# Statistics one batch sooner and normalisation in the third head, in the second attention of a two-layer cross-attention model

## The chip, the core and the metric

One core of a Trainium2 chip. The metric is the device time of one execution in microseconds (us); lower is better. The kernel works in fp32; large products are made of three products of rounded parts (fp32r), so that TensorE has three matmuls for one.
## What is computed

32 batches of 100 rows of width 256 (`x`), and for each batch a context of 361 rows (`ctx`). The stage that the change is in is the second attention, 8 heads of width 64:

```python
x = x + attention0(layernorm(x), ctx)                  # 16 heads
x = x + experts0(layernorm(x))                         # one of 8 experts for each row
x = x + attention1(layernorm(x), ctx)                  # 8 heads: the stage of the change
x = x + experts1(layernorm(x))                         # 8 of 32 experts and a shared one

def attention1(x, context):
    q, k, v = heads(x @ Wq), heads(context @ Wk), heads(context @ Wv)
    attn = softmax(q @ k.T * 64 ** -0.5)
    return (attn @ v).reshape(n, 512) @ Wo + bo

def layernorm(x):
    return (x - mean(x)) / sqrt(var(x) + 1e-5)
```

The rows of the experts' result `y` lie sorted by expert in memory, so the second attention first fetches a batch's rows back by index and adds them, scaled by `alpha`, to `x`.

## The kernel before

`attention1_block` writes out one instruction list for each engine by hand. All five lists walk the same order: for each turn b from -4 to 32, for each head h from 0 to 7, n = 8 b + h. A turn b does, side by side, work for several batches. The engines meet only by semaphores (a `wait_ge` stands in the engine's own queue, so that everything behind it waits too).

What stands for one head in each list:

- TensorE (lines 1180 to 1204): scores(n) (L1088), then, in heads 0 to 3 of even turns, a quarter of the q projection of two batches (L1110); in head 5 the two transposes of the normalised rows of batch b + 4 (L1101); then the transposes of the probabilities of head n - 3 (L1118), the weighted sums of two heads in odd heads (L1132), the key projection of batch b + 1 in heads 0 to 3 and its value projection in heads 5 to 7 (both L61), and `project_out` of batch b - 1 in head 4 (L1157). `project_out` waits for the third `k_lower` of batch b + 1 (line 1155).
- VectorE (lines 977 to 1007): the row maximum of head n (L905), `k_lower` (L962) in heads 1 to 4, the reciprocal of the row sum of head n - 1 (L913), the copy of the transposed probabilities of head n - 3 (L919), in heads 0 to 3 of even turns a copy of q (L955), and then, for batch b + 4: `combine` (L923: x + alpha y) in head 0, `statistics` (L928) in head 1, `deviation` (L934 and L936: mean, variance + eps) in head 2, `layer_norm` (L942) in head 4 and `copy_normed` (L947) in head 5.
- GpSimd (lines 878 to 892): the normalise of head n - 1 (L865: probabilities times the reciprocal row sum), `split_q` of batch b + 1 in head 1 (L844, two halves), `gather` of batch b + 6 in head 2 (L851), in head 3 `invert_deviation` of batch b + 4 (L860: (var + eps) to the power -0.5) and `add_bo` of batch b - 1 (L869), and the split of the context of batch b + 2 in head 5 (L827).
- ScalarE (lines 1061 to 1075): the exponentials (L1028), the high parts of keys, q and context.
- SyncE: loads of the context and the copies between partitions that stack keys and swap q.

So normalised rows go, for one batch within one turn: `deviation` on VectorE (head 2), `invert_deviation` on GpSimd (head 3, behind head 2's normalise), `layer_norm` on VectorE (head 4), the transposes on TensorE (head 5). The buffers `mv`, `var`, `rstd` and `xn` are two deep and `y` three deep.

The rows that `split_q` waits for (lines 839 to 841) are those of the two batches whose gathers may still be under way.

Of the kernel before, what the change touches and what calls it, by code (L numbers as in the profile page):

```python
# [709 lines left out]
def attention1_block(nc, x, ident, stats, alpha, slot, ys_dram, ctx_dram, wq_dram, wk_dram, wv_dram, wo_dram, bo_dram):  # L710
# [5 lines left out]
    with ExitStack() as ctx:  # L716
# [50 lines left out]
        def exists(b):  # L767
            return 0 <= b < NB
# [51 lines left out]
        @block.gpsimd  # L820
        def _(pool):
            for j in two:
                nc.gpsimd.memset(ql[j][:, :, :].bitcast(F32), 0.0).then_inc(cleared, 1)

            def split_ctx(b):
                pool.wait_ge(ctx_high, b + 1)
                nc.gpsimd.tensor_tensor(ctx_s[b % 2][1][:, :, :], ctx_t[b % 2][:, :, :],  # L827
                                        ctx_s[b % 2][0][:, :, :].bitcast(F32), ALU.subtract).then_inc(ctx_low, 1)

            def split_w(w_s, n):  # L830
                pool.wait_ge(w_high, n + 1)
                nc.gpsimd.tensor_tensor(w_s[1][:, :, :], w_raw[:, :, :], w_s[0][:, :, :].bitcast(F32),
                                        ALU.subtract).then_inc(w_low, 1)

            def split_q(b):
                pool.wait_ge(q_high, 4 * b + 2)
                if b >= 2:
                    pool.wait_ge(s_done, (b - 1) * H)
                for y_b in (b + 3, b + 4):
                    if exists(y_b):  # L840
                        pool.wait_ge(gathered[y_b % 3], 16 * (y_b // 3 + 1))
                for j in two:
                    rows = slice(64 * j, 64 * j + 64)
                    nc.gpsimd.tensor_tensor(halves(ql[b % 2])[rows, :, j, :], q_t[b // 2 % 2][rows, :, of_batch(b)],  # L844
                                            halves(qh[b % 2])[rows, :, j, :].bitcast(F32), ALU.subtract).then_inc(q_low, 1)
                    pool.wait_ge(q_low, 2 * b + j + 1)

            def gather(b):
                if b >= 3:
                    pool.wait_ge(combined, b - 2)  # L850
                nc.gpsimd.indirect_dma_start(  # L851
                    out=y[b % 3][:, :], out_offset=None, in_=ys_dram,
                    in_offset=bass.IndirectOffsetOnAxis(ap=slot[:, b:b + 1], axis=0),
                    bounds_check=SLOTS - 1).then_inc(gathered[b % 3], 16)

            def invert_deviation(b):
                pool.wait_ge(var_ready, b + 1)
                if b >= 2:
                    pool.wait_ge(xn_ready, b - 1)
                nc.gpsimd.tensor_tensor(rstd[b % 2][:, :], var[b % 2][:, :], minus_half[:, :], ALU.pow).then_inc(rstd_ready, 1)  # L860

            def normalise(n):
                b, h = n // H, n % H
                pool.wait_ge(inv_ready, n + 1)
                nc.gpsimd.tensor_scalar(prob[n % 6][:, 0:NK], prob[n % 6][:, 0:NK], row_inv[:, b % 2, h:h + 1], None,  # L865
                                        ALU.mult).then_inc(n_ready, 1)

            def add_bo(b):
                nc.gpsimd.tensor_tensor(x[:, b, :], x[:, b, :], bo[:, :], ALU.add).then_inc(xb_ready, 1)  # L869

            gather(0)
            gather(1)
            nc.gpsimd.memset(minus_half[:, :], -0.5).then_inc(halves_set, 1)
            pool.wait_ge(halves_set, 1)
            split_w(wk_s, 0)
            split_w(wv_s, 1)
            pool.wait_ge(loaded, 48)
            for b in range(-4, NB + 1):
                for h in range(H):
                    n = b * H + h  # L880
                    if head_exists(n - 1):
                        normalise(n - 1)
                    if h == 1 and exists(b + 1):
                        split_q(b + 1)
                    if h == 2 and exists(b + 6):
                        gather(b + 6)
                    if h == 3 and exists(b + 4):
                        invert_deviation(b + 4)
                    if h == 3 and exists(b - 1):
                        add_bo(b - 1)  # L890
                    if h == 5 and exists(b + 2):
                        split_ctx(b + 2)

        @block.vector
        def _(dve):
# [25 lines left out]
            def combine(b):  # L921
                dve.wait_ge(gathered[b % 3], 16 * (b // 3 + 1))
                nc.vector.scalar_tensor_tensor(x[:, b, :], y[b % 3][:, :], alpha[:, b:b + 1], x[:, b, :], ALU.mult,  # L923
                                               ALU.add).then_inc(combined, 1)
# [49 lines left out]
                dve.wait_ge(xb_ready, b + 1)  # L974
                nc.vector.tensor_tensor(x[:, b, :], ps_x[0][0:S, 0:D], x[:, b, :], ALU.add).then_inc(x_ready, 1)

            for b in range(-4, NB + 1):
                for h in range(H):
                    n = b * H + h
                    if head_exists(n):  # L980
                        reduce(n)
                    if h == 0 and exists(b):
                        evacuate_v(b, 2)
                    if 1 <= h <= NCH and exists(b + 1):
                        k_lower(b + 1, h - 1)
                    if head_exists(n - 1):
                        invert(n - 1)
                    if head_exists(n - T_LAG):
                        copy_transposed(n - T_LAG)
                    bank = ps_p[(n - T_LAG) % 2]  # L990
                    if h < NCH and group_exists(b):
                        copy_q(b // 2 + 1, h, bank)
                    if exists(b + 4):
                        if h == 0:
                            combine(b + 4)
                        if h == 1:
                            statistics(b + 4)
                        if h == 2:
                            deviation(b + 4)
                        if h == 4:  # L1000
                            layer_norm(b + 4)
                        if h == 5:
                            copy_normed(b + 4, bank)
                    if h == 5 and exists(b - 1):
                        add_out(b - 1)
                    if h >= 6 and exists(b + 1):
                        evacuate_v(b + 1, h - 6)

        @block.scalar
        def _(act):  # L1010
# [47 lines left out]
            split_w(wk_s, wk_loaded)  # L1058
            act.wait_ge(cleared, CLEARED)
            split_w(wv_s, wv_loaded)  # L1060
            for b in range(-4, NB + 1):
                for h in range(H):
                    n = b * H + h
                    if 1 <= h <= NCH and exists(b + 1):
                        k_upper(b + 1, h - 1)
                    if head_exists(n):
                        probs(n)
                    if h == 0 and exists(b + 1):
                        own_q(b + 1)
                    if h == 3 and exists(b - 1):  # L1070
                        copy_out(b - 1)
                    if h == 4 and exists(b + 2):
                        split_ctx(b + 2)
                    if h in (5, 6) and exists(b + 1):
                        swapped_q(b + 1, h - 5)

        @block.tensor
        def _(pe):
# [98 lines left out]
            pe.wait_ge(cleared, CLEARED)  # L1177
            pe.wait_ge(loaded, 48)
            pe.wait_ge(w_low, 2)
            for b in range(-4, NB + 1):  # L1180
                for h in range(H):
                    n = b * H + h
                    if head_exists(n):
                        scores(n)
                    bank = ps_p[(n - T_LAG) % 2]
                    bank_free(min(n - T_LAG, NB * H - 1))
                    if h < NCH and group_exists(b):
                        project_q(b // 2 + 1, h, bank)
                    if h in (4, 5) and group_exists(b):
                        pe.wait_ge(qp_ready, NCH * (b // 2 + 1) + h - 1)  # L1190
                    if h == 5 and exists(b + 4):
                        transpose_normed(b + 4, bank)
                    if h == 7 and exists(b + 4):
                        pe.wait_ge(xt_ready, b + 5)
                    if head_exists(n - T_LAG):
                        transpose(n - T_LAG)
                    if h % 2 == 1 and head_exists(n - PV_LAG):
                        weighted(n - PV_LAG)
                    if h < NCH and exists(b + 1):
                        project_k(b + 1, h)  # L1200
                    if h == 4 and exists(b - 1):
                        project_out(b - 1)
                    if h >= 5 and exists(b + 1):
                        project_v(b + 1, h - 5)
# [947 lines left out]
```

## Time and profile before

| | us |
|---|---|
| median of 3 runs | 2761.9 (2761.42 to 2762.02) |
| the profiled execution, its own time | 2767.59 |
| its span | 2765.9 |
| mean granted clock over the span | 0.928 |
| TensorE busy (matmuls) | 2392.1, 86% of the span |
| VectorE, ScalarE, GpSimd busy | 1702.3, 1162.9, 1390.2 |

The page shows one execution. The second attention lies between 1060 and 1790 us of the span; its first scores (L1088) start at 1105.63. A turn is named here by its b, and its stretch goes from the start of the scores of its head 0 to that of the next turn's: turn 0 starts at 1105.63, turn 1 at 1128.64, turn 3 at 1170.75, turn 18 at 1494.30, turn 27 at 1688.42. A wait is shown in square brackets behind the instruction that waited, with what released it. From turn 28 on no batch is left to normalise, from turn 26 on none to gather.

### The profile page before, as it was taken

The page shows a single profiled execution, that of the slowest core. Times are in us where ns is not written, and L with a number is a line of the kernel's source. Part 1 is how long each engine was busy: PE and PEld are TensorE (multiplying, and loading weights), DVE is VectorE, ACT ScalarE, POOL GpSimd, SP SyncE. Part 2 cuts the span into 40 slices and gives each one's busy share as a digit, 9 for nine tenths or more (in the row PEclk, how much of TensorE's full clock was granted, in tenths as well). Part 3 has the DMA queues.
Part 4 walks back from the last instruction along what each step waited for, and adds up shares of the span by engine and source line. Part 5 has one row for each costly group of instructions (what it writes and reads, how often), then busy time and mean ns, then how long its engine had stood idle before and what let it go on. Part 6 is the DMA issues. An engine that isn't in the chain of part 4 may idle for free. (4 is left out here: it accounts for less than half of the span.)

```text
span 2765.9 us, 52487 instructions
## 1 busy us (share of the span) xinstructions
PE 2392.1 (86%) x18157; PEld 2116.1 (77%) x18157; DVE 1702.3 (62%) x3875; ACT 1162.9 (42%) x2307; POOL 1390.2 (50%) x1255
## 2 busy tenths in 40 slices
PE   3399999997088885999999999746999999999999
PEld 2278888887088884777878778645999999999998
DVE  6477777776366773666666666435555555555555
ACT  1055555554066662555555555422333333333333
POOL 2444454543556674677777776522343333333433
PEclk9699999996599997999999999857999999999999
DMA  3355554541255453222222222220000000000001
GB/s 100 107 116 118 115 121 111 117 100 78 97 197 187 175 178 93 62 68 73 63 68 64 67 72 59 52 70 23 18 13 15 17 11 17 17 11 17 17 11 48
DMA packets 142805, 205.11 MB, mean 74 GB/s; under 512 B 43236, under 2 KB 123948, under 8 KB 137004
## 3 DMA queue, kind: packets, MB, share of 16 engines
q1 hardware_dynamic: 123116, 167.00, 22.0%
q0 software_dynamic: 19520, 35.91, 4.6%
q8 instruction: 100, 1.64, 0.2%
q14 instruction: 69, 0.57, 0.1%
HBM read 109.76 MB, written 26.87 MB: 49 GB/s over the span
## 5 line engine op out<-in xcount | busy, mean ns | idle before, releaser
L1969 POOL TENSOR_TENSOR e_hid_s<-e_hid,e_hid_s 128x512 fp32r<-128x512 f32 (+1 forms) x231 | 271.5, 1175 | 537.7 <-ACT e_hid_s L2029 537.7
L865 POOL TENSOR_SCALAR a_prob<-a_prob,a_row_inv 100x361 f32<-100x361 f32 x256 | 310.2, 1213 | 180.1 <-DVE a_row_inv L913 175.4
L1998 DVE TENSOR_TENSOR e_hid<-e_sg,e_ps_u 128x512 f32<-128x512 f32 (+1 forms) x231 | 145.6, 630 | 385.8 <-ACT e_sg L2022 320.7
L61 PE MATMUL e_ps_g<-all_x_s,e_w_s 128*128 128x512 f32 (+1 forms) x1386 | 325.5, 370 | 31.0 <-POOL e_w_s L1961 31.0
L1982 DVE SCALAR_TENSOR_TENSOR all_acc<-e_ps_d,e_wt,all_acc 128x256 f32<-128x256 f32 x825 | 343.0, 475 | 1.2 <-PE e_ps_d L61 1.2
L61 PEld LDWEIGHTS e_ps_d<-e_w_s,e_hid_s 128*128 128x128 f32 x2475 | 325.3, 190 | 12.2 <-POOL e_hid_s L1969 2.0
L61 PE MATMUL e_ps_d<-e_w_s,e_hid_s 128*128 128x256 f32 x2475 | 332.6, 282 | 1.4 <-POOL e_hid_s L1969 1.4
L61 PE MATMUL e_ps_u<-all_x_s,e_w_s 128*128 128x512 f32 (+1 forms) x1386 | 321.0, 367 | 0.0
L436 DVE TENSOR_REDUCE a_neg_max<-a_ps_e 100x1 f32<-100x361 f32 x512 | 248.0, 526 | 71.8 <-PE a_ps_e L619 70.9
L61 PEld LDWEIGHTS e_ps_g<-all_x_s,e_w_s 128*128 128x128 f32 x1386 | 241.2, 190 | 54.4 <-POOL e_w_s L1961 31.1
L61 PEld LDWEIGHTS e_ps_u<-all_x_s,e_w_s 128*128 128x128 f32 x1386 | 253.9, 188 | 31.8
L2029 ACT CAST e_hid_s<-e_hid 128x512 fp32r<-128x512 f32 (+1 forms) x231 | 132.9, 575 | 339.6 <-DVE e_hid L1998 225.7
L61 PE MATMUL a_ps_x<-a_wv_s,a_ctx_s 128*128 128x256 f32 (+3 forms) x1152 | 259.2, 363 | 6.4 <-DVE a_o_row L465 6.4
L1028 ACT ACTIVATE a_prob<-a_ps_s,a_neg_max 100x361 f32<-100x361 f32 x256 | 144.2, 563 | 266.7 <-DVE a_neg_max L905 257.2
L61 PE MATMUL a_ps_x<-a_ctx_s,a_wk_s 128*128 128x362 f32 x1152 | 243.8, 349 | 6.4 <-POOL a_wv_s L393 2.1
L905 DVE TENSOR_REDUCE a_neg_max<-a_ps_s 100x1 f32<-100x361 f32 x256 | 135.6, 530 | 180.5 <-PE a_ps_s L1088 179.3
L2022 ACT ACTIVATE e_sg<-e_ps_g 128x512 f32<-128x512 f32 (+1 forms) x231 | 127.7, 553 | 243.0 <-PE e_ps_g L61 243.0
L61 PEld LDWEIGHTS a_ps_x<-a_wv_s,a_ctx_s 128*128 128x128 f32 (+1 forms) x1152 | 183.7, 191 | 44.4 <-DVE a_o_row L465 13.8
L61 PEld LDWEIGHTS a_ps_x<-a_ctx_s,a_wk_s 128*128 128x128 f32 x1152 | 193.1, 195 | 25.3 <-DVE all_x L471 10.0
L521 ACT ACTIVATE a_prob_t<-a_ps_g 128x600 f32<-128x600 f32 x256 | 170.1, 665 | 48.6 <-PE a_ps_g L609 48.5
L1258 POOL TENSOR_TENSOR w_w_s<-w_w,w_w_s 128x1024 fp32r<-128x1024 f32 x74 | 175.0, 2402 | 23.6 <-ACT w_w_s L1252 23.2
L373 POOL DMA_DIRECT2D a_qs<-a_mt x128 | 66.1, 521 | 221.8 <-ACT a_mt L515 221.6
(220 smaller groups left out, 4530.4 us busy)
## 6 DMA issues: line engine op xcount, KB each, us to landing
w_w<-in_w SPq DMA_DIRECT2D x40, 1024.0 KB, 6.9
a_ks<-a_kl SPq DMA_DIRECT2D x256, 90.5 KB
a_ks<-a_kt_s SPq DMA_DIRECT2D x256, 90.2 KB, 3.0
e_w<-in_we SPq DMA_DIRECT2D x33, 384.0 KB, 3.0
a_ctx<-in_ctx POOLq DMA_DIRECT2D x32, 361.0 KB, 3.5
a_ks<-a_kt_s POOLq DMA_DIRECT2D x128, 90.2 KB, 2.9
a_ctx<-in_ctx SPq DMA_DIRECT2D x32, 361.0 KB, 3.3
a_qs<-q_parts SPq DMA_DIRECT2D x96, 100.0 KB, 4.1
```

The source lines that it names most:

```text
L61: ins = nc.tensor.matmul(out, x, y, start=first and n == 0, stop=last and n == len(parts) - 1)
L436: nc.vector.tensor_reduce(neg_max[:, b % 2, h:h + 1], ps_e[n % 2][0:S, 0:NK], AX.X, ALU.max, negate=True).then_inc(max_ready, 1)
L521: nc.scalar.activation(prob_t[n % 4][:, :], ps_g[n % 2][:, G_AT:G_AT + GW], ACT.Exp).then_inc(p_ready, 1)
L865: nc.gpsimd.tensor_scalar(prob[n % 6][:, 0:NK], prob[n % 6][:, 0:NK], row_inv[:, b % 2, h:h + 1], None, ALU.mult).then_inc(n_ready, 1)
L905: nc.vector.tensor_reduce(neg_max[:, b % 2, h:h + 1], ps_s[n % 3][0:S, 0:NK], AX.X, ALU.max, negate=True).then_inc(max_ready, 1)
L1028: nc.scalar.activation(prob[n % 6][:, 0:NK], ps_s[n % 3][0:S, 0:NK], ACT.Exp, bias=neg_max[:, b % 2, h:h + 1], accum_out=row_sum[:, b % 2, ...
L1258: tensor_tensor(low, w, high.bitcast(F32), ALU.subtract).then_inc(self.w_low, 1)
L1969: nc.gpsimd.tensor_tensor(hid_s[q][1][:, 0:cols], hid[q][:, 0:cols], hid_s[q][0][:, 0:cols].bitcast(F32), ALU.subtract).then_inc(hid_low, 1)
L1982: nc.vector.scalar_tensor_tensor(acc[:, t, :], ps_d[k][:, 0:D], wt[p][:, t:t + 1], acc[:, t, :], ALU.mult, ALU.add).then_inc(acc_ready, 1)
L1998: nc.vector.tensor_tensor(hid[q][:, 0:cols], sg[q][:, 0:cols], ps_u[q][:, 0:cols], ALU.mult).then_inc(hid_ready, 1)
L2022: nc.scalar.activation(sg[q][:, 0:cols], ps_g[q][:, 0:cols], ACT.Silu).then_inc(s_ready, 1)
L2029: nc.scalar.copy(hid_s[q][0][:, 0:cols], hid[q][:, 0:cols]).then_inc(hid_high, 1)
```

## The change

All five loops start one turn earlier (-5). Gather, its wait in `split_q`, `combine`, `statistics`, `deviation` and `invert_deviation` are for one batch further than before: a batch passes through them one turn sooner. `deviation` moves from head 2 to head 3 and `invert_deviation` from head 3 to head 4. `layer_norm` stays with batch b + 4 and moves from head 4 to head 2; `copy_normed` and TensorE's transposes stay in head 5. No instruction is added or removed.

```diff
@@ split_q, GpSimd
-                for y_b in (b + 3, b + 4):
+                for y_b in (b + 4, b + 5):
@@ GpSimd's loop
-            for b in range(-4, NB + 1):
+            for b in range(-5, NB + 1):
...
-                    if h == 2 and exists(b + 6):
-                        gather(b + 6)
-                    if h == 3 and exists(b + 4):
-                        invert_deviation(b + 4)
+                    if h == 2 and exists(b + 7):
+                        gather(b + 7)
+                    if h == 4 and exists(b + 5):
+                        invert_deviation(b + 5)
                     if h == 3 and exists(b - 1):
                         add_bo(b - 1)
@@ VectorE's loop
-            for b in range(-4, NB + 1):
+            for b in range(-5, NB + 1):
...
+                    if exists(b + 5):
+                        if h == 0:
+                            combine(b + 5)
+                        if h == 1:
+                            statistics(b + 5)
+                        if h == 3:
+                            deviation(b + 5)
                     if exists(b + 4):
-                        if h == 0:
-                            combine(b + 4)
-                        if h == 1:
-                            statistics(b + 4)
                         if h == 2:
-                            deviation(b + 4)
-                        if h == 4:
                             layer_norm(b + 4)
                         if h == 5:
                             copy_normed(b + 4, bank)
@@ the loops of ScalarE and TensorE
-            for b in range(-4, NB + 1):
+            for b in range(-5, NB + 1):
```

## Rows read from the trace of the kernel before

**Rows 1.** Waits of the second attention: us in total, times, longest.

```profile
DVE a_xn L942 <- POOL a_rstd L860: 27.4, 15, 1.9
PE a_ps_p L1101 <- DVE a_xn L942: 26.9, 14, 3.2
```

**Rows 2.** The 13 odd turns 1 to 25 as stretches, and their sum: us, busy us, PEclk.

```profile
1128.64:1149.53 20.89, 18.70 (x141) 15.60 (x140) 14.05 (x38) 11.13 (x26) 16.03 (x14) 1.00 0.28 70
1170.75:1193.17 22.42, 20.23 (x141) 16.77 (x140) 14.05 (x38) 11.12 (x26) 16.02 (x14) 0.92 0.26 65
...
sum 284.02, PE 255.57 PEld 211.92 DVE 182.70 ACT 144.59 POOL 208.32; mean PE 19.66 PEld 16.30 DVE 14.05 ACT 11.12 POOL 16.02
```

**Rows 3.** Stretches: turn 0, turn 27, the slow clock within turn 3.

```profile
1105.63:1128.64 23.01, 19.55 (x117) 16.85 (x115) 13.17 (x37) 10.82 (x25) 13.84 (x12) 0.85 0.25 62
1688.42:1707.54 19.12, 18.71 (x141) 15.60 (x140) 13.81 (x38) 11.11 (x26) 14.51 (x13) 1.00 0.28 70
1185.55:1188.97 3.42, 3.42 (x12) 2.71 (x12) 0.57 (x2) 0.04 (x1) 2.29 (x2) 0.50 0.01 2
```

**Rows 4.** GpSimd's timeline in turn 3: start, us, engine, line, operation, out<-in [idle before].

```profile
1176.14 2.16 POOL L844 TENSOR_TENSOR a_ql<-a_q_t,a_qh 64x400 fp32r<-64x400 f32 x2
1178.40 1.19 POOL L865 TENSOR_SCALAR a_prob<-a_prob,a_row_inv 100x361 f32<-100x361 f32 x1
1179.78 1.16 POOL L851 DMA_INDIRECT a_y<-sorted_out,all_slot  x1 [0.19 <-issue]
1180.99 1.22 POOL L865 TENSOR_SCALAR a_prob<-a_prob,a_row_inv 100x361 f32<-100x361 f32 x1
1182.17 0.58 POOL L860 TENSOR_TENSOR a_rstd<-a_var,a_minus_half 100x1 f32<-100x1 f32 x1
1182.72 0.71 POOL L869 TENSOR_TENSOR all_x<-all_x,a_bo 100x256 f32<-100x256 f32 x1
1183.42 1.56 POOL L865 TENSOR_SCALAR a_prob<-a_prob,a_row_inv 100x361 f32<-100x361 f32 x1
```

**Rows 5.** VectorE's timeline in turn 3.

```profile
1176.45 0.45 DVE L919 COPY a_prob_t<-a_ps_p 128x300 f32<-128x300 f32 x1
...
1177.53 0.53 DVE L962 TENSOR_TENSOR a_kl<-a_ps_x,a_ks 128x362 fp32r<-128x362 f32 x1
...
1179.40 0.53 DVE L905 TENSOR_REDUCE a_neg_max<-a_ps_s 100x1 f32<-100x361 f32 x1 [0.91 <-PE a_ps_s L1088]
...
1182.78 1.14 DVE L942 TENSOR_SCALAR a_xn<-all_x,a_mv,a_rstd 100x256 f32<-100x256 f32 x1 [1.93 <-POOL a_rstd L860]
```

**Rows 6.** TensorE's timeline in turn 3.

```profile
1179.74 0.45 PE L1118 MATMUL a_ps_p<-all_ident,a_prob 100*128 100x100 f32 x3 [0.37 <-POOL a_prob L865]
1180.02 1.89 PE L1157 MATMUL a_ps_x<-a_wo,a_o_t 128*100 128x256 f32 x8
...
1184.07 0.36 PE L1101 MATMUL a_ps_p<-all_ident,a_xn 100*128 100x100 f32 x2 [1.82 <-DVE a_xn L942]
```

**Rows 7.** Timelines of VectorE, GpSimd (twice) and TensorE in turn 18, an even one.

```profile
1506.98 0.68 DVE L942 TENSOR_SCALAR a_xn<-all_x,a_mv,a_rstd 100x256 f32<-100x256 f32 x1
...
1506.97 1.19 POOL L865 TENSOR_SCALAR a_prob<-a_prob,a_row_inv 100x361 f32<-100x361 f32 x1
...
1501.94 1.19 POOL L865 TENSOR_SCALAR a_prob<-a_prob,a_row_inv 100x361 f32<-100x361 f32 x1
...
1505.43 0.42 PE L1118 MATMUL a_ps_p<-all_ident,a_prob 100*128 100x100 f32 x3
```

**Rows 8.** TensorE's timeline before turn 0 and in it.

```profile
1090.10 0.57 PE L1101 MATMUL a_ps_p<-all_ident,a_xn 100*128 100x100 f32 x2 [2.64 <-DVE a_xn L942]
...
1099.66 0.39 PE L1101 MATMUL a_ps_p<-all_ident,a_xn 100*128 100x100 f32 x2 [1.75 <-DVE a_xn L942]
...
1118.64 0.57 PE L1101 MATMUL a_ps_p<-all_ident,a_xn 100*128 100x100 f32 x2 [3.21 <-DVE a_xn L942]
```

**Rows 9.** GpSimd's timeline in turn 0.

```profile
1115.94 1.20 POOL L865 TENSOR_SCALAR a_prob<-a_prob,a_row_inv 100x361 f32<-100x361 f32 x1
```

More of the change, by code:

```diff
@@ L1179, in _ @@
             pe.wait_ge(w_low, 2)
-            for b in range(-4, NB + 1):
+            for b in range(-5, NB + 1):
                 for h in range(H):
```

## The prediction

> **What bounds the kernel now.** I read the waits first. In the second attention (1105 to 1785 us) TensorE's largest wait is for the normalised rows `a_xn`: 26.9 us in 14 waits, and VectorE waits before that operation for `a_rstd`, 27.4 us in 15 [rows 1]. So the chain is GpSimd's power (L860), VectorE's normalisation (L942), TensorE's transposes (L1101).
>
> Then the stretches, one for each turn of the batch loop, from one batch's first scores to the next batch's. Even turns project q for two batches and show no such wait (turn 18's L942 has none before it [rows 7]). The 13 odd turns from 1 to 25 sum to 284.02 us with TensorE busy 255.57; 5 of them take 20.9 us, as the first, and 8 take 22.4 to 22.5, as the second [rows 2]. The second kind has a stretch of half clock: from 1185.55 to 1188.97 the granted clock is 0.50, the 1.2 GHz level, and it follows the idle before 1184.07 [rows 3, 6]. Turn 27 is the same work except that no row is left to gather (GpSimd 14.51 us in place of 16.02), so its reciprocal deviation comes early; it takes 19.12 us at full clock, TensorE busy for 18.71 of them [rows 3]. It shows an odd turn without the wait: 1.77 us less than 20.89, nearly the whole 1.82 us wait [rows 6], and 3.3 less than 22.42.
>
> Last the order inside an odd turn, the one from 1170.75. GpSimd works with pauses of 0.2 us at most from 1176.14: the two halves of split_q, head 1's normalise, the gather, head 2's normalise (to 1182.21), and only then L860, add_bo and head 3's normalise [rows 4]. VectorE has nothing else to do after 1180.85 and stands before L942 for 1.93 us [rows 5]. TensorE, with head 5's scores done at 1182.25, stands until 1184.07 [rows 6].
>
> **Part 1: L942 to head 2, with the statistics a turn sooner.** L860 for a batch is now issued in the turn before, in head 4, some 15 us ahead of its reader. VectorE does not wait, and `a_xn` is ready before TensorE comes to L1101 in head 5. What is late next is the transposes of head 2's probabilities (L1118), which stand right behind L1101 and need head 2's normalise. That ends at 1182.21, and TensorE arrives at 1182.25: the margin is thin, but the two transposes of L1101 (0.36 us) lie between. After that GpSimd has add_bo (0.71) and head 3's normalise (1.2), done by 1184.1 to 1184.5, while TensorE has its transposes, a weighted sum, a V projection and head 6's scores first. In turn 27, in that same order, no further wait of size came [rows 3]. GpSimd has 16.0 us of work in a turn of 19.5 and does not become the bound. An odd turn is worth 19.12 plus what part 2 adds.
>
> **Part 2: where L942 falls.** In the odd turn VectorE is free for it at 1176.90 [rows 5], and there GpSimd is in split_q's first half [rows 4]. The trace of before shows two prices. Beside add_bo, a tensor-tensor operation of GpSimd, L942 took 1.14 us and the normalise queued behind took 1.56 in place of 1.19 to 1.22: GpSimd lost 0.36 [rows 4, 5]. Beside a normalise it took 0.68 and GpSimd nothing (1.19) [rows 7]. So GpSimd's price is between 0 and 0.36 us; I take 0.36, as split_q is a tensor-tensor operation too. Before, the price fell behind head 2's normalise, where nobody waited. Now it falls ahead of head 1's, and TensorE already waits 0.37 us for that one in head 4 of odd turns [rows 6]: all 0.36 is TensorE's. Head 2's normalise and TensorE's arrival in head 5 then shift together. An odd turn becomes 19.48 us.
>
> The Trainium skill weighs in here ("SBUF — State Buffer", section "Who interferes with whom"): whoever of VectorE in a two-port mode and GpSimd issues first has the shared ports for the whole instruction and the other fully blocks. The rows of add_bo agree; the row beside the normalise does not, as neither stood still for the other's length. By the page the sum is the one below; by the normalise row it would be 5 us better (14 times 0.36).
>
> VectorE's own delay: L942 is 0.68 to 1.14 us, the deviation that leaves head 2 is 0.36, so the work of head 3 starts 0.3 to 0.8 us later. In odd turns VectorE has 0.91 us of idle before the next reduction [rows 5]. Head 3's k_lower, done at 1178.06 [rows 5], is what project_out waits for, and that starts at 1180.02 [rows 6]: 1.96 us of cover. If that were gone, each further us would be TensorE's. In even turns the normalise of head 1 runs from 1501.94 to 1503.13 and TensorE transposes it at 1505.43 [rows 7], so 0.36 us there is hidden by 2.3. I cost the even turns at nothing.
>
> **Part 3: deviation to head 3, power to head 4, gather and its wait one batch further.** Same instructions, same number, so no engine gets more work. The gather stays in head 2 and split_q still asks for rows gathered a turn earlier. L860 (0.58 us) moves behind add_bo and head 3's normalise, and these come 0.58 us sooner. SyncE's queue is not touched. Zero.
>
> **Part 4: the ends.** Turn 0: TensorE arrives at 1115.43 and waits 3.21 us [rows 8]. Head 2's normalise ends at 1117.14 [rows 9], so the transposes of probabilities start then and not at the end of L1101, 1118.64 + 0.57: I take 2.1 us of gain. The upper bound adds the clock that this turn lost, 23.01 x (1 - 0.85) = 3.4 [rows 3]: 5.5. Start: the one turn more holds only batch 0's statistics and a gather. Waits of 2.64 and 1.75 us for `a_xn` stand at 1090.10 and 1099.66 [rows 8], so 0 to 4.4 us could go; but the key projection behind them also waits for the split of the context on GpSimd, and the values for the keys, so I take 0.8, near the lower end. Turn 27 had no wait and now pays 0.36.
>
> **The sum.** Odd turns 1 to 25: 284.02 - 13 x 19.48 = 30.8. Turn 0: 2.1. Start: 0.8. Turn 27: -0.36. Together 33.3 us. The profiled execution took 2767.6 us (span 2765.9), so it becomes 2734.3; the median of the runs, 2761.9, is 5.7 below the profiled execution, and the same saving gives **2728.6**. Of the 33.3, 12.2 us are the half-clock stretches (8 times 22.42 - 20.89).
>
> **The rivals.** A measurement of this kernel can tell about 0.2%, 5.5 us, from no change.
>
> A, the sum as it stands: 2728.6, with its own range 2722 to 2735.
>
> B, the half-clock stretches stay. Five odd turns had the same 1.82 us idle and kept the full clock, so the idle alone does not decide, and some idle of 0.7 us remains. Against it: turn 27, with 0.41 us of idle, kept the full clock [rows 3]. Gain 33.3 - 12.2 = 21.1: 2740.8.
>
> C, no price for GpSimd and all of turn 0: 284.02 - 13 x 19.12 = 35.5, plus 5.5 and 0.8, gives 41.8: 2720.1. For it the row beside the normalise.
>
> D, the wait only changes its name: head 2's normalise comes so late that TensorE stands before L1118 as long as it stood before L1101. This needs GpSimd to lose 1.8 us between split_q and head 2's normalise; the largest loss in the rows is 0.36. About 2760.
>
> E, slower. L942 in head 2 does not get in between GpSimd's instructions, which follow each other with 0.2 us or less between. It stands through split_q, head 1's normalise and the gather, to 1180.94 [rows 4], and ends at 1181.35, 4.2 us late. From 1.96 us on TensorE waits in project_out: 2.2 us in each odd turn and by the like count some 0.5 in each even one, 14 x 2.7 = 38 against the 33 saved: 2767. For it: L942 stood a whole add_bo [rows 5]. Against: it got in before the very next instruction.
>
> That the change does not do what it says is excluded by the order in the code: every wait for `a_rstd` then names a value produced a turn before.
>
> **How the numbers follow.** A 0.60, B 0.16, C 0.14, D 0.05, E 0.05. The time is A's, 2728.6. The range 2719 to 2743 takes in A, B and C with a little for the spread of the run, and leaves D and E out, 1 in 10. Faster by over 0.2%: A, B, C, 0.90. Within 0.2%: D, 0.05. Slower: E, 0.05.
>
> **What would show it.** The wait of L1101 for `a_xn` is gone from TensorE's waits; L942 has no wait for `a_rstd` and takes about 0.7 to 1.1 us beside split_q; odd turns are all alike, 19.1 to 19.6 us, even ones 21.2; the wait of L1118 for L865 in odd turns grows from 0.37 to about 0.7; no stretch of granted clock 0.50 between turns 1 and 31. The prediction is wrong if odd turns stay above 20 us, if even turns grow (VectorE's head 3 then has no cover), or if a wait of L1157 for `a_kl` appears.

## The result, and the profile after

| | before | after |
|---|---|---|
| median | 2761.66 us (4 runs, 2759.94 to 2762.02) | 2718.98 us (4 runs, 2715.38 to 2720.56) |
| ratio | | 0.9845, 95% interval 0.9828 to 0.9862 |
| the profiled execution (span) | 2767.59 (2765.9) | 2715.38 (2713.6) |
| scores of turn 0 to the last scores | 669.97 | 625.55 |

The changed kernel is 42.7 us faster by the medians; a second measurement (e7, below) has 2711.93 against 2764.10, ratio 0.9813 (0.9800 to 0.9827). The forecast was 2728.6, with 2719 to 2743 around it: the direction and the mechanism came as foretold, the saving was 42.7 where 33.3 was forecast, and the time lies just outside the range, by 0.02 us in the first measurement and by 7 in the second.

The two profiled executions differ by more, 52.2 us: 44.4 of it in the loop, 4.1 between the stage's first load and its first scores, 2.4 between the last scores and the end of the stage, where before fell into half clock and after did not, and 1.9 us ahead of the stage, where nothing was changed; behind the stage the changed kernel took 0.6 us more. The last three are not counted as the change's. The profiled execution of before lies 5.9 us above its median and that of after 3.6 below its own, so 9.5 of the 52.2 us are not in the medians.

TensorE's waits in the second attention of the changed kernel (in total, times, longest):

```profile
PE a_ps_p L1119 <- POOL a_prob L865: 9.0, 21, 1.6
PE a_ps_v L1133 <- DVE a_prob_t L919: 1.5, 2, 0.8
PE a_ps_x L1158 <- ACT a_o_t L1057: 0.7, 1, 0.7
```

The wait of the transposes for `a_xn` (L1102 here, L1101 before), 26.9 us in [rows 1], is gone from turn 0 on. The waits for head 1's normalised probabilities remain.

The 13 odd turns from 1 to 25 as stretches, with their sum (us, busy us of each engine with instructions, clock, DMA), in place of [rows 2]:

```profile
1118.66:1137.63 18.97, 18.60 (x142) 15.72 (x141) 13.34 (x38) 11.12 (x26) 15.50 (x14) 1.00 0.28 65
1158.64:1177.59 18.95, 18.59 (x142) 15.71 (x141) 13.35 (x38) 11.13 (x26) 15.49 (x14) 1.00 0.27 64
...
sum 246.41, PE 241.67 PEld 204.22 DVE 173.62 ACT 144.66 POOL 200.41; mean PE 18.59 PEld 15.71 DVE 13.36 ACT 11.13 POOL 15.42
```

All odd turns are alike now, 18.90 to 18.97 us at full clock. Before they were of two kinds, 20.9 and 22.4, and the sum was 284.02, so it is now 37.6 us less. Turn 0, turn 4 (even), turn 27 and the whole loop, in place of [rows 3]:

```profile
1099.65:1118.66 19.01, 17.18 (x116) 15.09 (x115) 13.10 (x37) 10.81 (x25) 13.83 (x12) 1.00 0.36 92
1177.59:1198.61 21.02, 21.02 (x157) 18.44 (x156) 14.48 (x42) 11.32 (x26) 16.01 (x15) 1.00 0.32 80
1638.28:1657.16 18.88, 18.52 (x142) 15.68 (x140) 12.54 (x34) 11.21 (x26) 13.94 (x12) 1.00 0.30 71
1099.65:1725.20 625.55, 616.74 (x4613) 530.92 (x4612) 430.68 (x1231) 351.20 (x817) 482.26 (x428) 1.00 0.29 69
```

The kernel before, for the even turn and the loop, which do not stand among the rows read ahead:

```profile
1193.17:1214.40 21.23, 21.21 (x157) 18.36 (x156) 14.85 (x42) 11.32 (x26) 15.70 (x14) 1.00 0.28 68
1105.63:1775.60 669.97, 635.49 (x4613) 539.21 (x4612) 445.59 (x1236) 351.04 (x817) 486.85 (x430) 0.97 0.26 64
```

Turn 0 is 4.0 us shorter and even turns 0.21 us each; no stretch of half clock is left in the loop of this execution (clock 1.00 against 0.97). Turn 3 as GpSimd, VectorE and TensorE went through it, in place of [rows 4], [rows 5] and [rows 6]:

```profile
1164.02 2.15 POOL L844 TENSOR_TENSOR a_ql<-a_q_t,a_qh 64x400 fp32r<-64x400 f32 x2
1166.27 1.19 POOL L865 TENSOR_SCALAR a_prob<-a_prob,a_row_inv 100x361 f32<-100x361 f32 x1
...
1168.88 1.22 POOL L865 TENSOR_SCALAR a_prob<-a_prob,a_row_inv 100x361 f32<-100x361 f32 x1
```

```profile
1164.70 0.52 DVE L942 TENSOR_SCALAR a_xn<-all_x,a_mv,a_rstd 100x256 f32<-100x256 f32 x1
1165.14 0.52 DVE L905 TENSOR_REDUCE a_neg_max<-a_ps_s 100x1 f32<-100x361 f32 x1
...
1167.29 0.54 DVE L905 TENSOR_REDUCE a_neg_max<-a_ps_s 100x1 f32<-100x361 f32 x1 [0.48 <-PE a_ps_s L1089]
```

```profile
1167.61 0.45 PE L1119 MATMUL a_ps_p<-all_ident,a_prob 100*128 100x100 f32 x3 [0.36 <-POOL a_prob L865]
...
1169.96 0.34 PE L1102 MATMUL a_ps_p<-all_ident,a_xn 100*128 100x100 f32 x2
1170.15 0.48 PE L1119 MATMUL a_ps_p<-all_ident,a_prob 100*128 100x100 f32 x3
```

L942 starts at 1164.70, within split_q's first half, without a wait, takes 0.52 us, and split_q's two halves take the same 2.15 us as before. TensorE goes from the scores to the transposes of `a_xn` at 1169.96 and on to the probabilities at 1170.15 without idle, though head 2's normalise ended only at 1168.88 + 1.22 = 1170.10.

### The profile page after: what moved, and what is told of

It is laid out like the page before. It is cut to its first block and busy times, and to the rows that moved or that the text cites. A ratio compares the mean times of both kernels' runs of the same rounds, so it can differ in the third digit from the quotient of the medians.

```text
span 2713.6 us, 52486 instructions
## 1 busy us (share of the span) xinstructions
PE 2370.4 (87%) x18157; PEld 2106.7 (78%) x18157; DVE 1686.4 (62%) x3875; ACT 1163.0 (43%) x2307; POOL 1388.2 (51%) x1255
## 3 DMA queue, kind: packets, MB, share of 16 engines
q1 hardware_dynamic: 123116, 167.00, 22.4%
## 5 line engine op out<-in xcount | busy, mean ns | idle before, releaser
L61 PE MATMUL a_ps_x<-a_wv_s,a_ctx_s 128*128 128x256 f32 (+3 forms) x1152 | 246.8, 351 | 7.7 <-DVE a_o_row L465 6.5
L61 PEld LDWEIGHTS a_ps_x<-a_wv_s,a_ctx_s 128*128 128x128 f32 (+1 forms) x1152 | 175.9, 184 | 43.2 <-DVE a_o_row L465 13.8
```

The source lines that it names most:

```text
L61: ins = nc.tensor.matmul(out, x, y, start=first and n == 0, stop=last and n == len(parts) - 1)
```

## The experiments

The theory: TensorE stood before L1101 because L860 stood behind the gather and head 2's normalise in GpSimd's queue; once L860 is out of that order the whole wait goes, and the half clock with it. Against it: the place of L942 in head 2 brings the saving or costs a part of it; GpSimd is the bound, so that the wait takes another name; the half clock stays. All runs are compared with the kernel before on the same chip; e1 to e4 share one chip, e5 to e8 another.

**e1: layer_norm back in head 4** (changed kernel)

```diff
-                        if h == 2:
+                        if h == 4:
                             layer_norm(b + 4)
```

> The changed kernel with layer_norm back in head 4; only the statistics and the power stay one turn sooner. Theory (the saving is the power no longer standing in front of the normalisation within its turn): L942 then follows head 4's copy at once, 10.1 us into an odd turn, ends before TensorE's arrival at 11.5, and the wait is gone: odd turns 18.96 to 19.1 us, even ones 21.0 to 21.2, no half clock between turns 1 and 31, within 5 us of the changed kernel (2719 to 2724). Rival (the place in head 2 brings the saving): odd turns near 20.9, over 2750.

Measured: 2724.39 us, ratio 0.9855 (0.9834 to 0.9877). Even turns 21.06, no half clock from turn 1 on, and no wait for `a_xn` from turn 1 on. Ten of the twelve odd turns from 1 to 23 took 19.31 to 19.34 us, but turns 9 and 13 took 18.98. The stretches of turns 3 and 13, then head 2's normalise on GpSimd in each, then L942 in each:

```profile
1164.28:1183.61 19.33, 18.76 (x142) 15.70 (x140) 13.79 (x38) 11.13 (x26) 15.86 (x14) 1.00 0.27 62
1365.88:1384.87 18.99, 18.60 (x142) 15.70 (x141) 13.39 (x38) 11.12 (x26) 15.52 (x14) 1.00 0.28 67
```

```profile
1174.54 1.57 POOL L865 TENSOR_SCALAR a_prob<-a_prob,a_row_inv 100x361 f32<-100x361 f32 x1
...
1376.15 1.22 POOL L865 TENSOR_SCALAR a_prob<-a_prob,a_row_inv 100x361 f32<-100x361 f32 x1
```

```profile
1174.29 0.75 DVE L942 TENSOR_SCALAR a_xn<-all_x,a_mv,a_rstd 100x256 f32<-100x256 f32 x1
...
1375.89 0.41 DVE L942 TENSOR_SCALAR a_xn<-all_x,a_mv,a_rstd 100x256 f32<-100x256 f32 x1
```

L942 starts 0.25 us ahead of the normalise in turn 3 and 0.26 in turn 13. In turn 3 it takes 0.75 us and the normalise 1.57; in turn 13 they take 0.41 and 1.22, as if alone. The turns differ by 0.34 us, about what the normalise lost. So the statistics one turn sooner bring nearly all of the saving, the place in head 2 the rest. And the price that the prediction put on the odd turns exists, 0.35 us on GpSimd and as much on TensorE, but here and not in head 2. The two turns that escaped it, 9 and 13, are those with the greatest distance between the two starts (0.257 and 0.262 us; the other ten have 0.20 to 0.25); whether that is the reason no run tests.

**e4: only the gather moved** (kernel before)

```diff
-                    if h == 2 and exists(b + 6):
+                    if h == 6 and exists(b + 6):
                         gather(b + 6)
```

> The kernel before with one edit: the gather moves from head 2 to head 6, so that all turns are like turn 27 on GpSimd. Theory: L860 starts 1.4 us sooner, at 10.0 us; odd turns 19.12, even ones 21.06, no half clock: 284.0 - 13 x 19.12 = 35.5 and 13 x 0.16 = 2.1 give about 2724. Rival (turn 27 was short for another reason, as the missing combine on VectorE): odd turns stay above 20.5, above 2745.

Measured: 2718.95 us, ratio 0.9847 (0.9830 to 0.9863), the changed kernel's own ratio. Turns 3 and 4:

```profile
1156.26:1175.38 19.12, 18.70 (x141) 15.59 (x140) 13.82 (x38) 11.13 (x26) 15.74 (x15) 1.00 0.31 76
1175.38:1196.45 21.07, 21.07 (x157) 18.34 (x156) 14.59 (x42) 11.31 (x26) 15.70 (x15) 1.00 0.28 68
```

19.12 us, as turn 27 of [rows 3]; the reading of that turn was right. One DMA's issue out of the way of L860 does nearly as much as all of the change: the profiled loop took 630.31 us, 625.55 and 627.29 (e7) with the change, and 669.97 before.

VectorE and GpSimd in turn 3:

```profile
1166.84 0.81 DVE L942 TENSOR_SCALAR a_xn<-all_x,a_mv,a_rstd 100x256 f32<-100x256 f32 x1 [0.48 <-POOL a_rstd L860]
...
1166.77 0.72 POOL L869 TENSOR_TENSOR all_x<-all_x,a_bo 100x256 f32<-100x256 f32 x1
1167.48 1.25 POOL L865 TENSOR_SCALAR a_prob<-a_prob,a_row_inv 100x361 f32<-100x361 f32 x1
```

L942 starts 0.07 us behind the start of add_bo, as it does in [rows 4, 5], but takes 0.81 us for 1.14, and the normalise behind add_bo takes 1.25 us for 1.56.

**e3: only the power moved, ahead of head 2's normalise** (kernel before)

```diff
+                    if h == 3 and exists(b + 4):
+                        invert_deviation(b + 4)
                     if head_exists(n - 1):
                         normalise(n - 1)
...
-                    if h == 3 and exists(b + 4):
-                        invert_deviation(b + 4)
```

> The kernel before with one edit: in head 3 GpSimd does the power (L860) ahead of head 2's normalise. Theory (L942 waits for L860, and that only for its place in GpSimd's queue): L860 starts at 10.2 us into the turn, L942 ends near 11.5, and head 2's normalise ends at 12.0, 0.2 us after TensorE wants it: the wait of 1.82 becomes 0 to 0.4, odd turns 19.1 to 19.5, no half clock: 2722 to 2732. Rival (the wait only changes its name: GpSimd is the bound and TensorE stands before L1118 as long): odd turns 20.5 or more, above 2745.

Measured: 2732.30 us, ratio 0.9888 (0.9866 to 0.9910); odd turns 19.89, 0.4 us over the range of the theory, without half clock. The wait left from turn 1 on (in total, times, longest), and turn 3 on GpSimd and on VectorE:

```profile
PE a_ps_p L1101 <- DVE a_xn L942: 10.6, 13, 0.8
```

```profile
1172.54 0.59 POOL L860 TENSOR_TENSOR a_rstd<-a_var,a_minus_half 100x1 f32<-100x1 f32 x1
1173.11 1.22 POOL L865 TENSOR_SCALAR a_prob<-a_prob,a_row_inv 100x361 f32<-100x361 f32 x1
...
1173.16 1.31 DVE L942 TENSOR_SCALAR a_xn<-all_x,a_mv,a_rstd 100x256 f32<-100x256 f32 x1 [0.75 <-POOL a_rstd L860]
```

L860 came 1.2 us sooner into the turn, as foretold. What was not: L942, started 0.05 us behind the normalise, stood for all of it and ended 0.15 us after it (1.31 us), so TensorE still waited 0.8. The order in GpSimd's queue is the cause of the wait; L942's own length decides how much of it is left. Turn 0 kept a longer wait, and no half clock came with it (the turn on TensorE, and its stretch with the clock):

```profile
1113.60 0.36 PE L1101 MATMUL a_ps_p<-all_ident,a_xn 100*128 100x100 f32 x2 [2.34 <-DVE a_xn L942]
```

```profile
1101.43:1121.19 19.76, 17.17 (x117) 14.99 (x115) 13.48 (x37) 10.83 (x25) 13.99 (x12) 1.00 0.32 81
```

**e5: a wait put back** (changed kernel)

```diff
-                        if h == 2:
+                        if h == 4:
+                            if exists(b - 1):
+                                dve.wait_ge(xb_ready, b)
                             layer_norm(b + 4)
```

> The changed kernel with layer_norm in head 4 and one wait put ahead of it: for this turn's add_bo on GpSimd (L869), which ends 0.7 us after head 2's normalise. It puts back a wait of TensorE between the old 1.82 us and none. Theory (the half clock comes with the long idle alone, not with where it stands): L942 ends near 12.6 us into an odd turn, TensorE waits 1.1 to 1.4 us, odd turns take 20.1 to 20.4 us and none or at most 3 of 13 has a stretch of half clock; even turns 21.0 to 21.2; near 2735. Rival (any wait of over 1 us there halves the clock as often as before, 8 in 13): odd turns of two kinds, 20.3 and 21.8; near 2745.

Measured: 2741.30 us, ratio 0.9920 (0.9904 to 0.9935), between the theory's 2735 and the rival's 2745. The wait (1.24 us of it in turn 0), and the stretches of turns 3 and 5:

```profile
PE a_ps_p L1104 <- DVE a_xn L942: 19.1, 13, 1.5
```

```profile
1160.47:1181.03 20.56, 18.71 (x141) 15.58 (x140) 13.69 (x38) 11.12 (x26) 15.68 (x14) 1.00 0.28 71
1202.10:1224.19 22.09, 20.23 (x142) 16.76 (x141) 13.68 (x38) 11.12 (x26) 15.67 (x14) 0.92 0.26 66
```

TensorE waited 1.49 us in each odd turn from 1 to 23, a bit more than expected; 11 of these 12 turns took 20.6 us at full clock and one, turn 5, 22.09 with a stretch of half clock. With the old 1.82 us it was 8 of 13, with 0.81 (e3) none. In the odd turns the stretches thus became rarer with a shorter idle. But its length alone does not decide: in turn 0 a wait of 2.34 us (e3) brought no half clock, while a stretch of it followed waits of 1.73 us (e4), 1.58 (e6, e7, e8) and 1.24 (e1), and none followed the same 1.58 in the changed kernel's first profile nor the same 1.24 here. Which wait is followed by a stretch, these runs don't show.

L942 and the normalise beside it, in turn 3:

```profile
1172.65 0.65 DVE L942 TENSOR_SCALAR a_xn<-all_x,a_mv,a_rstd 100x256 f32<-100x256 f32 x1 [2.09 <-POOL all_x L869]
...
1172.59 1.19 POOL L865 TENSOR_SCALAR a_prob<-a_prob,a_row_inv 100x361 f32<-100x361 f32 x1
```

L942 starts 0.06 us behind the normalise here and 0.05 in e3. Here it takes 0.65 us, there 1.31.

**e6: L942 twice** (changed kernel)

```diff
+                nc.vector.tensor_scalar(spare[b % 2][:, :], x[:, b, :], mv[b % 2][:, 0:1], rstd[b % 2][:, :],
+                                        ALU.subtract, ALU.mult)
```

> The changed kernel with L942 issued twice in head 2, the second time into a spare tile that nobody reads. The second stands beside split_q's second half and beside the start of head 1's normalise. Theory (GpSimd pays only if VectorE's operation runs when GpSimd's next instruction starts, and then up to 0.36 us, which in an odd turn is TensorE's): head 1's normalise takes up to 1.55 in place of 1.19 and odd turns 18.96 to 19.32; at most 5 us over the changed kernel; even turns stay at 21.01, as VectorE's cover of 1.9 us there holds. Rival (VectorE has no room in heads 2 and 3): even turns grow too and the kernel is over 10 us slower than the changed one.

Measured: 2717.94 us, ratio 0.9826 (0.9810 to 0.9841), beside 0.9813 for the changed kernel on the same chip: no difference that can be told. Turn 3 on VectorE, then on GpSimd:

```profile
1167.95 0.52 DVE L943 TENSOR_SCALAR a_xn<-all_x,a_mv,a_rstd 100x256 f32<-100x256 f32 x1
1168.39 1.19 DVE L945 TENSOR_SCALAR a_spare<-all_x,a_mv,a_rstd 100x256 f32<-100x256 f32 x1
```

```profile
1167.27 2.15 POOL L845 TENSOR_TENSOR a_ql<-a_q_t,a_qh 64x400 fp32r<-64x400 f32 x2
1169.53 1.20 POOL L866 TENSOR_SCALAR a_prob<-a_prob,a_row_inv 100x361 f32<-100x361 f32 x1
```

The second copy stood through split_q's second half and took 1.19 us, and GpSimd lost nothing: 2.15 us for split_q, 1.20 for the normalise. Odd turns stayed at 18.97, even ones at 21.01 to 21.03. (In even turns L942 starts some 0.08 us ahead of a normalise, which takes 1.30 us, here as in the changed kernel; TensorE does not wait for it.) The prediction's 0.36 us of GpSimd in this place does not come even with twice the cause, and VectorE's cover in heads 2 and 3 holds an extra microsecond.

**e2: split_q to head 3, the gather to head 6** (changed kernel)

```diff
-                    if h == 1 and exists(b + 1):
+                    if h == 3 and exists(b + 1):
                         split_q(b + 1)
-                    if h == 2 and exists(b + 7):
+                    if h == 6 and exists(b + 7):
                         gather(b + 7)
```

> The changed kernel with split_q moved from head 1 to head 3 and the gather from head 2 to head 6. Theory (the 0.37 us that TensorE still waits in head 4 of each odd turn is head 1's normalise standing behind split_q, and nothing else holds an odd turn): the wait of L1118 goes, odd turns take 18.6 us, 15 x 0.37 = 5.5 us less than the changed kernel: about 2713. Rival (GpSimd's load moves the wait to head 6 or 7, behind split_q and the context's split): odd turns stay at 18.96 or grow, 2719 or more.

Measured: 2704.29 us, ratio 0.9785 (0.9766 to 0.9804), the fastest of all. Turns 3 and 4:

```profile
1155.86:1174.21 18.35, 18.35 (x142) 15.75 (x141) 13.34 (x38) 11.12 (x26) 14.85 (x14) 1.00 0.29 65
1174.21:1195.23 21.02, 21.02 (x157) 18.42 (x156) 14.47 (x42) 11.32 (x26) 16.61 (x16) 1.00 0.31 80
```

TensorE is busy for the whole of both. The odd turn fell by 0.61 us where the 0.37 of idle was foretold, and the loop by 11 us (614.8 against 625.6) where 5.5 were. In the odd turn 0.18 of the other 0.24 us lies in head 4, and is what a wait costs beside its idle, below; turn 0, which was not in the estimate, gave 1.6 us of the 11 by itself. The edit moves two operations, and does not tell apart what each of them gave.

**e8: the same moves without the earlier statistics** (kernel before; split_q in head 4)

```diff
-                    if h == 1 and exists(b + 1):
+                    if h == 4 and exists(b + 1):
                         split_q(b + 1)
-                    if h == 2 and exists(b + 6):
+                    if h == 6 and exists(b + 6):
                         gather(b + 6)
```

> The kernel before with the gather in head 6 and split_q in head 4; statistics, power and layer_norm stay as before, one batch in one turn. Theory (all of the loss was GpSimd's order in heads 1 to 3; the statistics need not come a turn sooner): L860 starts at 8.8 to 9.0 us, L942 follows head 4's copy without a wait, L1118 has no wait in head 4; odd turns 18.3 to 18.6 us, even ones 21.0 to 21.1, near the best of the runs so far (0.978 to 0.981). Rival (without the earlier statistics a wait for rstd stays): odd turns over 18.9, 0.984 or more.

Measured: 2705.38 us, ratio 0.9790 (0.9777 to 0.9804). Turns 3 and 4:

```profile
1158.22:1176.56 18.34, 18.34 (x141) 15.69 (x140) 13.40 (x38) 11.12 (x26) 15.59 (x15) 1.00 0.33 82
1176.56:1197.63 21.07, 21.07 (x158) 18.35 (x157) 14.59 (x42) 11.32 (x26) 15.82 (x15) 1.00 0.29 69
```

As fast as e2 within the intervals, with every batch's statistics and normalisation in one turn as before. Only turn 0 keeps a wait for `a_xn` (1.58 us).

**e7: the changed kernel again**

> The changed kernel itself, for a comparison on the same chip with the runs beside it. Theory: 0.984 to 0.986 of the kernel before; in the trace no wait of L1101 in turns 1 to 27, odd turns 18.96 us, even ones 21.01. Rival (the first measurement of it was a lucky one, and the forecast's 0.988 holds): 0.987 to 0.989.

Measured: 2711.93 us (2710.32 to 2720.97), ratio 0.9813 (0.9800 to 0.9827): below what the theory named as well as the rival's 0.987. Its turns from 1 on are those of the first measurement (18.97 and 21.01), and its profiled loop is 1.7 us longer, so no difference in the loop was seen that could explain the lower ratio; where it comes from is open. The change is worth 1.4% to 2%.

## Why the prediction was wrong in size

**The chain and the wait: right.** L942 waits for nothing, L1102 waits for nothing in turns 0 to 27, and the chain that was read from the waits is confirmed by e4 and e3, each of which removes the wait or half of it by GpSimd's order alone. The thin margin held: the transposes of `a_xn` covered the last of head 2's normalise. The wait of L1118 in head 4 stayed at 0.37 us and did not grow to 0.7, which belongs to the step below.

**Half clock: right.** All stretches between turns 1 and 31 went, 12.2 us by the sum. Rival B did not come; e5, with one stretch in twelve turns, shows that it was not excluded.

**Part 2, the price of L942's place: the step that failed.** The prediction had two rows, 0.36 and 0, and took 0.36 "as split_q is a tensor-tensor operation too". The odd turns were to take 19.48 us and took 18.96. That makes 6.8 us over 13 turns, and 4.7 of them (13 times 0.36) are the price that was not paid. The reason given for 0.36 does not hold: it is not the price of a tensor-tensor operation of GpSimd. Beside split_q, which is one, nothing was paid here or in e6, and beside add_bo itself the trace of before had a second price, in turn 27, the very turn that the 19.12 us were taken from:

```profile
1699.00 0.80 DVE L942 TENSOR_SCALAR a_xn<-all_x,a_mv,a_rstd 100x256 f32<-100x256 f32 x1 [0.49 <-POOL a_rstd L860]
```

There L942 starts 0.07 us behind add_bo, as in the 13 odd turns before it (0.06), but takes 0.80 us for 1.14 and the normalise behind add_bo 1.25 for 1.55; e4 has the same in every odd turn. GpSimd paid 0.36 us where L942 ran 0.49 us past the end of GpSimd's instruction (the odd turns 1 to 25 of before) and 0.35 in ten turns of e1, where L942 started first. It paid 0.05 or nothing where L942 ended 0.15 us past it (here, e3, e4, e6), though GpSimd's next instruction had started by then too. What makes L942 end at the one or the other is open: neither the type of GpSimd's operation nor the order of the two starts decides it, as before beside e4 and e3 beside e5 show, with the starts 0.05 to 0.07 us apart in all four. The rule of the Trainium skill ("SBUF — State Buffer", "Who interferes with whom") that whoever issues first has the shared ports and the other fully blocks fits e3 and e6 in so far as L942 outlasted GpSimd's instruction; it does not fit the 0.65 us of e5 and the 0.68 of [rows 7], nor does it tell turn 13 of e1 from turn 3.

**"I cost the even turns at nothing", and 19.12 as an odd turn without the wait: wrong by 0.21 and 0.16 us each.** Both took it that rows which come before TensorE's arrival cost nothing. Before, in turn 18, L942 ended at 1507.67 and the scores ended at 1507.90; the weight load of the first transpose started only then. After, in turn 4, it starts under the scores' matmul (1190.88 to 1191.21). The two weight-load rows, before and after:

```profile
1507.90 0.20 PEld L1101 LDWEIGHTS a_ps_p<-all_ident,a_xn 100*128 100x128 f32 x2 [0.31 <-issue]
```

```profile
1190.89 0.31 PEld L1102 LDWEIGHTS a_ps_p<-all_ident,a_xn 100*128 100x128 f32 x2
```

So a release that comes 0.2 us ahead still costs the overlap of one weight load, and no wait shows it. The other kernels agree: with L942 ending 13.39, 13.37 and 13.21 us into an even turn, whose scores of head 5 end at 13.6, the turn takes 21.24 (e3), 21.22 (before) and 21.06 (e1, e4); ending at 7.96, 21.01. The same loss of some 0.2 us stands beside the 0.37 us wait in head 4: head 4 takes 2.67 us with it and 2.13 without (e2). And the odd turns add up: to the 18.34 us without waits (e2, e8) come the wait of 0.37 in head 4 and one of 1.82, 1.49 or 0.81 in head 5; the turns took 20.89 (before), 20.57 (e5) and 19.89 (e3), 0.36 or 0.37 us more each, so 0.18 for each of the two waits. Over the loop this is 2.6 us in even turns and 2.1 in odd ones.

**Part 4, the ends: too low.** Turn 0 gave 4.0 us for 2.1 (its stretch of half clock went too in this execution; in e7's it came back and the turn took 20.49, so 2.5 is as good a value). The start of the stage gave 4.1 us for 0.8, 3.5 in e7. I had held it to the context's split and the key chain. The V projections of batch 0 before, and the key and V projections after:

```profile
1099.83 5.97 PE L61 MATMUL a_ps_x<-a_wv_s,a_ctx_s 128*128 128x512 f32 x18
```

```profile
1087.06 6.92 PE L61 MATMUL a_ps_x<-a_ctx_s,a_wk_s 128*128 128x362 f32 x24 [2.28 <-POOL a_ctx_s L827]
...
1095.40 4.42 PE L61 MATMUL a_ps_x<-a_wv_s,a_ctx_s 128*128 128x512 f32 x18 [1.24 <-DVE a_kl L962]
```

The keys start 29.1 us into the stage, for 31.3 before (30.2 in e7), and the V projections take 4.42 us for 5.97, as more of them run at full clock. The second is not shown to be the change's. The same stretch, from the stage's first load to the first scores, in the kernel before, in e3 and in e1:

```profile
1059.81:1105.63 45.82, 19.40 (x66) 16.51 (x67) 14.81 (x42) 10.01 (x13) 20.98 (x19) 0.60 0.41 120
...
1058.02:1101.43 43.41, 17.19 (x66) 14.38 (x67) 14.04 (x42) 10.01 (x13) 21.23 (x19) 0.65 0.42 122
...
1058.01:1103.09 45.08, 19.56 (x67) 16.80 (x67) 14.72 (x46) 10.01 (x13) 23.16 (x21) 0.59 0.43 123
```

e3 has the old lists, and its edit first acts in turn 0, behind this stretch; it took 2.4 us less than before's 45.82 all the same, with more of the full clock (0.65 for 0.60). e1 has the statistics a turn sooner and no more of the full clock than before (0.59), and gained 0.7. So the forecast's 0.8 for the order alone is not refuted, and 2.4 of the 4.1 us can be the level of the clock that the projections of one execution met.

Together: odd turns 37.6 for 30.8, even turns 2.6 for 0, turn 27 +0.24 for -0.36, turn 0 4.0 for 2.1, the start 4.1 for 0.8: 48.5 us in the profiled pair for 33.3. The two terms that every turn repeats, the price that was not paid (5.0 us with turn 27) and the weight loads (4.7), make 9.7; the medians were off by 9.6. That these agree is in part luck, as the ends gave some 5.5 us more in this pair of executions. Rival C, with no price and all of turn 0, gave 2720.1 and was the nearest; its chance was put at 0.14. It named the right term, but knew nothing of the weight loads.

## What to carry to other kernels

When a small operation is late, look at what stands ahead of it in its engine's queue: one DMA issue moved by four heads was worth nearly as much as the whole pipeline by one more batch, and moving split_q out of the same stretch as well gave about 0.5% more. A wait of TensorE cost its idle, plus 0.2 us of weight-load overlap, plus at times a stretch at half clock; a release that came just in time cost the 0.2 as well and showed in no list of waits. For a price of contention, read all rows of the same pair of operations and not one: here the pair had two prices, 0.36 and 0.05 us, in one trace. Where nothing in the rows tells which will come, keep the range as wide as both. And before a gain at the ends is put down to a change, look at the same stretch in a kernel that leaves it alone.

## What the runs showed of the hardware that was not expected

VectorE's L942 (100x256, fp32) took 0.41 us alone, and 0.52 to 1.80 beside GpSimd. Where it started within a GpSimd instruction it ended 0.15 us after that one's end in the changed kernel (0.52 us), e3 (1.31), e4 (0.81) and e6 (1.19), but 0.49 after it in the 13 odd turns 1 to 25 of before (1.14), and before it in e5 (0.65) and in [rows 7] (0.68). Where it started 0.20 to 0.25 us ahead of GpSimd's operation, that took 1.57 us for 1.22 in ten turns; where it started 0.26 ahead, 1.22 in two turns (e1); where it started 0.08 ahead, 1.30 (even turns of the changed kernel). The half clock followed 1.82 us of waiting in 8 of 13 turns, 1.49 in 1 of 12, 0.81 in none, and in turn 0 it followed 1.58 us in three of four executions but not 2.34 (e3). Each stretch of it in the odd turns lasted 3.4 us and cost 1.5.
